# Integer feed-forward and last stage by chunks: part of each moved into the attention loop ahead of it

## Chip, cores, metric

One Trainium2 chip, one core, one launch. The metric is device time in microseconds (us). The engines are named as the profile names them: PE (TensorE, matmuls and transposes), DVE (VectorE), ACT (ScalarE), POOL (GpSimd), SP (SyncE, here a queue of transfers).

## What is computed

Four layers of gated cross-attention, each followed by a feed-forward of its own kind, on `x` of 16 batches x 128 tokens x 128 features. The change touches the second layer's feed-forward (integer weights), the projections of the third layer that follow it, and the last layer's feed-forward (an int8 product). The reference, cut to these:

```python
def _layernorm(x, axis=-1, eps=1e-05):
    m = jnp.mean(x, axis=axis, keepdims=True)
    v = jnp.var(x, axis=axis, keepdims=True)
    return (x - m) / jnp.sqrt(v + eps)
...
    def _L1_ffn_ref(x, ln_gamma, ln_beta, fc1_q, fc1_scales, fc1_bias, fc2_q, fc2_scales, fc2_bias):
...
        residual = x
        mu = jnp.mean(x, axis=-1, keepdims=True)
        var = jnp.mean(jnp.square(x - mu), axis=-1, keepdims=True)
        h = (x - mu) * jax.lax.rsqrt(var + EPS) * ln_gamma + ln_beta
        hf = h.reshape(-1, H)
        w1 = _dequant(fc1_q, fc1_scales, G)
        y = hf @ w1 + fc1_bias
        y = jax.nn.silu(y)
        w2 = _dequant(fc2_q, fc2_scales, G)
        z = y @ w2 + fc2_bias
        return residual + 0.5 * z.reshape(residual.shape)
...
    def _L3_ffn_ref(lhs, rhs):
...
        lhs_scale = _absmax_scale(lhs, (2,))
        rhs_scale = _absmax_scale(rhs, (0,))
        q_lhs = jnp.clip(jnp.round(lhs / lhs_scale), -INT8_MAX, INT8_MAX).astype(jnp.int8)
        q_rhs = jnp.clip(jnp.round(rhs / rhs_scale), -INT8_MAX, INT8_MAX).astype(jnp.int8)
        acc = jax.lax.dot_general(q_lhs, q_rhs, (((2,), (0,)), ((), ())), preferred_element_type=jnp.int32)
        return acc.astype(jnp.float32) * lhs_scale * rhs_scale
...
    x = x + jnp.tanh(g_ffn[1]) * _L1_ffn_ref(_layernorm(x, axis=-1), L1_ffn_ln_gamma, L1_ffn_ln_beta, L1_ffn_fc1_q, L1_ffn_fc1_scales, L1_ffn_fc1_bias, L1_ffn_fc2_q, L1_ffn_fc2_scales, L1_ffn_fc2_bias)
...
    x = x + jnp.tanh(g_ffn[3]) * _L3_ffn_ref(_layernorm(x, axis=-1), L3_ffn_rhs)
```

The integer feed-forward is applied to a layernorm of `x` and norms that again; its "residual" is the first norm, not `x`.

## The kernel before

`x` stays on chip in `X` (token on the partition, 16 batches of 128 features). Every engine has its own program, and the stages stand in it one behind the other: `attention(0)`, `experts`, `attention(1)`, `quantised_mlp` (the integer feed-forward), `attention(2)`, `fixed_point_mlp`, `attention(3)`, `int8_product`. Engines meet only at semaphores, and each takes its instructions strictly in the order in which they are written. A chunk is four batches (512 tokens); there are four chunks.

An attention is one loop over steps `n`, a unit being a batch and four of its sixteen heads, 64 units in all. At step `n` PE multiplies the scores of unit `n` (L687), DVE takes their row maxima (`row_maxima`, L1529); for batch `b` PE transposes the maxima at step 4b+5 (L825), ACT scales them (NMZ or NHL), DVE splits them at step 4b+6 (`low`, L133). Eight steps behind the scores (twelve in attentions 2 and 3) PE forms the shifted scores (L756), ACT the exponential (L1187), PE the values (L770). For each batch there follow a copy by ACT (OC), transposes (L817), reciprocal and product on DVE (REC L1629, ON L1635), a transpose (L834), a copy (OT), the output product (L790), the update of `X` on DVE (L1576, semaphore `x_done`) and its statistics (`mv_done`). In attentions 2 and 3 these are at steps 4b+17 to 4b+26; the last loop step is 86. Between the engines' instructions of a step stand small jobs for other stages, each at a step number that a table at the head of the file gives. POOL sends the split maxima on by DMA (`maxima_rows`).

`quantised_mlp` before: DVE norms batches 0 to 7 twice within attention 1 (`two_norms` in five parts at `NORM_STEPS`), the other eight behind it. PE transposes by chunk (`norm_transposes`, L643), ACT applies gamma and beta (L1244), DVE splits into a high and a low half (`parts`, L1775 and L1776), PE multiplies twice by FC1 (L973, L974), ACT takes silu (L1254), PE multiplies by FC2 (`second`, L997; every such fp32 matmul stands as two in the trace). DVE adds the residual (L1789) and the bias (L1792) to all of `X`, then each chunk's product (L1799), and takes statistics. Then nine transposes of weights for a later stage (L986, copies L1264). Only when all four chunks are through does `attention(2)` begin with its own front: inverse root of 16 batches, a mask reduction over the rows (`keep`, L1545), normalising of two chunks (L1500), transposes (L662), halves, query products (L632 to L634), copies by ACT (`projected`, L1092) and the low half by DVE (L1372). SP puts these queries to memory and loads the first batches' stacks back (L403, L405, L375; batches 1 and 3 by POOL's `first_stacks`). The first scores wait for that.

`int8_product` before, all behind attention 3: DVE quantises the weights, normalises 16 batches (L1440), takes the row maxima (L1933), scales and rounds by chunk (L1938, L1940); PE transposes (L1053) and multiplies (L1061); DVE scales by column and by row and adds to `X` (L1949, L1954); SP stores each chunk (L472).

An inverse root is 12 dependent DVE instructions (`inverse_root`, L1430 to L1436); `order` makes each wait for the one ahead of it.

## Time and profile before

| | us |
|---|---|
| three runs | 894.03, 894.06, 896.59 |
| median | 894.06 |
| the profiled execution, its own time | 891.96 |
| its span | 889.8 |

Busy shares of the span: PE 76%, DVE 78%, ACT 59%, POOL 23%. A stage's limit can't be read from these, since the stages differ. The integer feed-forward with the front of attention 2 lies from 484 to 541 us in the span, attention 3 from 768 to 863, the last stage from 863 to the end. An instruction's row gives start and duration, engine and line, and in brackets the idle time ahead of it with what ended it.

### The profile page before, as it was taken

The numbers are of one execution on the slowest core, as the hardware profiler recorded it, in microseconds if no ns is written. First come the engines' busy times: TensorE is split into PE (matmuls) and PEld (weight loads), VectorE is DVE, ScalarE is ACT, GpSimd is POOL, SyncE is SP. The second block draws the span as 40 slices with busy tenths as digits, with TensorE's granted clock in tenths as the row PEclk, the third lists the DMA queues.
The fourth block names the chain that finished last, engine by engine and source line by source line (L and its number), as shares of the span: only waits on it lengthen the run. The fifth ranks groups of instructions, "written<-read, shape, count | busy, mean of one in ns | idle before, by whom it ended". The sixth has DMA issues, their size and how long they took to land.

```text
span 889.8 us, 22499 instructions
## 1 busy us (share of the span) xinstructions
PE 678.0 (76%) x8636; PEld 522.6 (59%) x8636; DVE 696.5 (78%) x1850; ACT 523.3 (59%) x931; POOL 206.4 (23%) x270
## 2 busy tenths in 40 slices
PE   0588897799999999799877855999959005588862
PEld 0366686567777777577765645888844005367641
DVE  6898777787797979887896865776587997777758
ACT  2355786799999999556545521665526212176641
POOL 3640286000000010005500003332310400344310
PEclk9999999899999999989998877999988556699995
DMA  6485320000000010043301002223010000223201
GB/s 232 136 259 159 96 62 12 15 1 1 2 2 21 12 31 14 12 136 94 85 17 25 1 1 72 75 75 85 18 25 1 0 0 0 72 57 75 45 3 47
DMA packets 90715, 46.19 MB, mean 52 GB/s; under 512 B 72809, under 2 KB 87570, under 8 KB 90226
## 3 DMA queue, kind: packets, MB, share of 16 engines
q1 hardware_dynamic: 83874, 38.22, 15.6%
q0 software_dynamic: 6736, 6.55, 2.5%
q8 instruction: 69, 1.13, 0.5%
q14 instruction: 36, 0.29, 0.1%
HBM read 30.80 MB, written 16.65 MB: 53 GB/s over the span
## 4 chain that ended last, share of the span: by engine, by line
PE 49%; DVE 30%; issue 10%; ACT 6%; DMA 3%; SPq 2%; POOL 0%; ACTq 0%; DVEq 0%; POOLq 0%
PE bank L632 6%; PE bank L633 6%; PE bank L634 6%; PE bank L770 5%; PE bank L687 4%; DVE NM L1529 4%; PE bank L756 4%; PE bank L817 2%; PE bank L1016 2%; PE bank L686 2%; PE bank L997 2%; PE bank L755 2%; PE bank L758 1%; PE bank L790 1%; DMA SQ<-qscr 1%
## 5 line engine op out<-in xcount | busy, mean ns | idle before, releaser
L1187 ACT ACTIVATE PR<-bank 128x512 f32<-128x512 f32 x256 | 151.4, 592 | 121.1 <-PE bank L758 66.1
L1529 DVE TENSOR_REDUCE NM<-bank 128x4 f32<-128x512 f32 x256 | 172.5, 677 | 33.0 <-PE bank L687 31.2
L687 PE MATMUL bank<-SK,SQ 128*128 128x128 f16 x1024 | 116.6, 230 | 25.6 <-DVE NM L1529 13.7
L756 PE MATMUL bank<-SQ,SK 128*128 128x128 f16 x1024 | 132.5, 221 | 0.5 <-ACT PR L1187 0.5
L133 DVE SCALAR_TENSOR_TENSOR REGION<-REGION,HS 128x512 f16<-128x512 f32 x144 | 104.2, 762 | 28.0 <-ACT REGION L1216 27.3
L1209 ACT ACTIVATE REGION<-bank,EXPERTS 128x512 f32<-128x512 f32 x144 | 108.4, 780 | 6.1 <-PE bank L634 5.3
L687 PEld LDWEIGHTS bank<-SK,SQ 128*128 128x128 f16 x1024 | 83.6, 104 | 47.7 <-DVE NM L1529 16.2
L632 PE MATMUL bank<-REGION 128*128 128x128 f16 x576 | 100.0, 221 | 4.2 <-DVE REGION L133 3.9
L1216 ACT ACTIVATE REGION<-REGION,EXPERTS 128x512 f16<-128x512 f32 x144 | 100.5, 727 | 0.0
L633 PE MATMUL bank<-REGION 128*128 128x128 f16 x576 | 99.9, 221 | 0.0
L634 PE MATMUL bank<-REGION 128*128 128x128 f16 x576 | 99.9, 221 | 0.0
L607 POOL DMA_DIRECT2D SQ<-NMR x128 | 69.6, 545 | 115.1 <-DVE NMR L133 103.1
L756 PEld LDWEIGHTS bank<-SQ,SK 128*128 128x128 f16 x1024 | 93.4, 99 | 2.4 <-issue 1.4
L770 PE MATMUL bank<-PR,VAF 128*32 128x128 f32 x2048 | 84.3, 281 | 0.2
L758 PE MATMUL bank<-NHL,SELW 128*128 128x128 f16 x512 | 72.5, 222 | 0.0
L632 PEld LDWEIGHTS bank<-REGION 128*128 128x128 f16 x576 | 56.9, 99 | 10.8 <-DVE REGION L133 7.6
L633 PEld LDWEIGHTS bank<-REGION 128*128 128x128 f16 x576 | 56.9, 99 | 3.2
L770 PEld LDWEIGHTS bank<-PR,VAF 128*32 128x32 f32 x2048 | 47.7, 110 | 16.6 <-ACT PR L1187 1.6
L634 PEld LDWEIGHTS bank<-REGION 128*128 128x128 f16 x576 | 56.9, 99 | 0.0
L632 PE MATMUL bank<-XT,REGION 128*128 128x512 f16 x144 | 55.1, 383 | 1.9 <-ACT REGION L1209 1.9
L633 PE MATMUL bank<-XT,REGION 128*128 128x512 f16 x144 | 55.1, 383 | 0.0
L634 PE MATMUL bank<-XT,REGION 128*128 128x512 f16 x144 | 54.9, 381 | 0.0
(299 smaller groups left out, 1503.7 us busy)
## 6 DMA issues: line engine op xcount, KB each, us to landing
SK<-kscr SPq DMA_DIRECT2D x64, 128.0 KB, 2.6
SQ<-qscr SPq DMA_DIRECT2D x224, 32.0 KB, 2.3
kscr<-PJH SPq DMA_DIRECT2D x32, 128.0 KB, 2.1
qscr<-PJH SPq DMA_DIRECT2D x32, 128.0 KB, 2.1
REGION<-up_w_in SPq DMA_DIRECT2D x3, 768.0 KB, 6.0
REGION<-down_w_in SPq DMA_DIRECT2D x3, 768.0 KB, 6.2
kscr<-PJL SPq DMA_DIRECT2D x16, 128.0 KB, 2.2
qscr<-PJL SPq DMA_DIRECT2D x16, 128.0 KB, 2.1
```

What stands on the lines that cost most here:

```text
L133: return engine.scalar_tensor_tensor(out=dst, in0=src, scalar=scale, in1=hi, op0=ALU.mult, op1=ALU.subtract)
L632: pe.matmul(dst, wh, xh, start=start, stop=False)
L633: pe.matmul(dst, wh, xl, start=False, stop=False)
L634: return pe.matmul(dst, wl, xh, start=False, stop=stop)
L687: mm = pe.matmul(dst[:, cols], SQ[:, slot, j, cols], SK[:, slot, cols], start=L != 2, stop=True)
L756: mm = pe.matmul(dst[:, cols], SK[:, slot, cols], SQ[:, slot, j, cols], start=L != 2, stop=L in NEAR)
L758: mm = pe.matmul(dst[:, cols], SELW[:, NG * j + g, :], NHL[:, b % 2, :], start=False, stop=True)
L770: mm = pe.matmul(bank[4 + b % 2][32 * g:32 * (g + 1), P * j:P * (j + 1)], VAF[:, at:at + 32], PR[:, j, P * g:P * (g + 1)], start=True, sto ...
L1187: act.activation(PR[:, m % 4, :], bank[2 + m % 2][:], ACT.Exp, scale=float(DK) ** -0.5).then_inc(exp_done, 1)
L1209: act.activation(G[:, s, i, :], bank[i][:], ACT.Gelu, bias=EXPERTS[:, e, i:i + 1], scale=EXPERTS[:, e, NI:NI + 1]).then_inc(gelu_done, 1)
L1216: act.activation(GH[:, s, i - 1, :], G[:, s, i - 1, :], ACT.Identity, scale=EXPERTS[:, e, NI + 1:NI + 2]).then_inc(gh_done, 1)
L1529: ins = dve.tensor_reduce(to, bank[n % 2][:].rearrange("p (g t) -> p g t", g=NG), AX.X, ALU.max, negate=True)
```

## The change

**Integer feed-forward.** The second norm is no longer computed from the first: DVE takes both inverse roots from the statistics of `X` in one chain (`two_roots`, 14 instructions), and POOL forms both normalised arrays (`normed_twice`) and adds residual and bias to `X` by chunk (`residual`). Chunks 0 and 1 are transposed at steps 66 and 67 of attention 1, ACT writes high half and full value (`norm_sums`, two activations a chunk), DVE the low half at 68 and 69, and FC1 of chunk 0 runs at step 76. The mask reduction moves to step 46 of attention 1. `quantised_mlp` goes by chunk, and the front of attention 2 for chunks 0 and 1 stands within it; the root of chunks 2 and 3 for attention 2 moves to its step 4.

**Last stage.** The weights are quantised at steps 35 to 38 of attention 3. Chunks 0 and 1 are normalised, scaled and rounded by DVE in small steps from 40 to 70, chunk 2 at 71 to 77. PE transposes and multiplies chunks 0 to 2 at 69 to 82. The products of chunks 0 and 1 are copied by ACT and scaled and added by POOL. Behind the loop stand chunk 3 and the sums of chunks 2 and 3.

```diff
-NORM_STEPS = (51, 53, 55, 57, 59)
+TWO_ROOTS_STEP = 51
+KEEP_STEP = 46
...
+R8_STEP = 37
+ROOT8 = (40, 56, 71)
+NORM8 = (44, 60, 75)
+MAX8 = (48, 64, 76)
+ROUND8 = (50, 66, 77)
+T8, COLS8, Z8 = (69, 71, 80), (70, 72, 81), (72, 73, 82)
+EVAC8 = (74, 75)
...
+            def normed_twice(chunks):
+                for b in range(BC * chunks[0], BC * (chunks[-1] + 1)):
+                    pool.tensor_scalar(XN2[:, b, :], X[:, b, :], MV[:, b, 0:1], R12[:, 1, b:b + 1], ALU.subtract, ALU.mult
+                                       ).then_inc(xn_ready[8], 1)
+            def residual(c):
+                for b in range(BC * c, BC * (c + 1)):
+                    ins = pool.tensor_scalar(XN1[:, b, :], X[:, b, :], MV[:, b, 0:1], R12[:, 0, b:b + 1], ALU.subtract, ALU.mult)
+                order(ins)
+                xc, nc_ = (v[:, BC * c:BC * (c + 1), :] for v in (X, XN1))
+                order(pool.tensor_tensor(nc_, nc_, b2.rearrange("p (o d) -> p o d", o=1).to_broadcast((P, BC, P)), ALU.add))
+                pool.tensor_tensor(xc, xc, nc_, ALU.add).then_inc(x_pre, 1)
+            pool.wait_ge(roots, 1)
+            pool.wait_ge(xt_mm[2], NC)
+            normed_twice((0, 1))
+            residual(0)
+            residual(1)
+            pool.wait_ge(roots, 2)
+            normed_twice((2, 3))
+            residual(2)
+            residual(3)
...
+            pool.wait_ge(r_cp, 2)
+            for c in range(2):
+                pool.wait_ge(z_sb, c + 1)
+                z = ZS[:, c, :].rearrange("p (b d) -> p b d", b=BC)
+                order(pool.tensor_tensor(z, z,
+                                         RSG.rearrange("p (o d) -> p o d", o=1).to_broadcast((P, BC, P)), ALU.mult))
+                for i in range(BC):
+                    ins = pool.tensor_scalar(z[:, i, :], z[:, i, :], LS[:, 0, BC * c + i:BC * c + i + 1], 1.0, ALU.mult, ALU.mult)
+                order(ins)
+                xc = X[:, BC * c:BC * (c + 1), :]
+                pool.tensor_tensor(xc, xc, z, ALU.add).then_inc(z_cols, 1)
...
+                    if L == 1 and n in (66, 67):
+                        pe.wait_ge(max_done, 2 * UNITS)
+                        quantised_transposes(n - 66, bank[n - 66])
+                    if L == 1 and n == 76:
+                        pe.wait_ge(fc_ready, 2)
+                        pe.wait_ge(exp_done, 2 * UNITS)
+                        first(0)
...
+                first(1)
+                pe.wait_ge(x_done, 2 * NB)
+                second(0)
+                block_transposes()
+                second(1)
+                pe.wait_ge(l2_cp, 2)
+                quantised_transposes(2, bank[7])
+                pe.wait_ge(l2_cp, 3)
+                quantised_transposes(3, bank[6])
+                first(2)
+                pe.wait_ge(h_sum, 3)
+                transposes(2, 0, bank[7])
+                second(2)
+                pe.wait_ge(h_sum, NC)
+                queries(2, 0, bank[6])
+                first(3)
+                transposes(2, 1, bank[7])
+                second(3)
+                pe.wait_ge(p_sum, query_job(2, 0) + 1)
+                queries(2, 1, bank[6])
...
+                for dst in (hi, H32[:, c % 2, :]):
+                    ins = act.activation(dst, of[:], ACT.Identity, bias=COLS[:, C_BETA:C_BETA + 1],
+                                         scale=COLS[:, C_GAMMA:C_GAMMA + 1])
+                ins.then_inc(h_sum, 1)
...
+                        norm_sums(2, bank[7])
+                        norm_sums(3, bank[6])
+                    if c == 2:
+                        hi_part(4, 0, bank[7])
+                        query_sums(2, 0, bank[6])
+                hi_part(4, 1, bank[7])
+                query_sums(2, 1, bank[6])
...
+            def two_roots(batches):
+                n = batches.stop - batches.start
+                v, t = (SMALL[:, at:at + 2 * n].rearrange("p (k b) -> p k b", k=2) for at in (0, 32))
+                order(dve.tensor_scalar(v[:, 0, :], MV[:, batches, 1], EPS, None, ALU.add))
+                order(dve.tensor_scalar(v[:, 1, :], MV[:, batches, 1], 1.0 + EPS, EPS * EPS, ALU.mult, ALU.add))
+                newton(v, R12[:, :, batches], t)
+                dve.tensor_scalar(R12[:, 0, batches], R12[:, 0, batches], TG[:, 5:6], None, ALU.mult).then_inc(roots, 1)
...
+            def masked_root(batches):
+                inverse_root(MV, batches)
+                order(dve.tensor_tensor(RSTD[:, batches], RSTD[:, batches], keep[:, batches], ALU.mult))
...
+                    if L == 1 and n == TWO_ROOTS_STEP:
+                        dve.wait_ge(mv_done, NB + 2 * BC)
+                        two_roots(slice(0, 2 * BC))
+                    if L == 1 and n in (68, 69):
+                        norm_lo(n - 68)
+                    if L == 2 and n == 4:
+                        masked_root(slice(2 * BC, NB))
...
-                for part in range(5):
-                    two_norms(NB // 2, NB, part)
-                    if part == 0:
-                        parts(0)
-                        parts(1)
-                for c in range(2, NC):
-                    parts(c)
-                order(dve.tensor_scalar(SCAL[:, 24:25], TG[:, 5:6], 0.5, None, ALU.mult))
-                order(dve.scalar_tensor_tensor(out=flat(X[:]), in0=flat(XN1), scalar=TG[:, 5:6], in1=flat(X[:]),
-                                               op0=ALU.mult, op1=ALU.add))
-                order(dve.tensor_scalar(SMALL[:, 128:256], ROWS[:, R_B2:R_B2 + P], SCAL[:, 24:25], None, ALU.mult))
-                order(dve.tensor_tensor(X[:], X[:],
-                                        SMALL[:, 128:256].rearrange("p (o d) -> p o d", o=1).to_broadcast((P, NB, P)),
-                                        ALU.add))
...
+                    dve.wait_ge(x_pre, c + 1)
+                    dve.scalar_tensor_tensor(out=xc, in0=bank[4 + c % 2][:], scalar=SCAL[:, 24:25], in1=xc,
+                                             op0=ALU.mult, op1=ALU.add).then_inc(f2_out, 1)
+                    dve.wait_ge(f2_out, c + 1)
+                    chunk_stats(c)
...
+                two_roots(slice(2 * BC, NB))
+                update(0)
+                masked_root(slice(0, BC))
+                norm_lo(2)
+                query_norm(0)
+                norm_lo(3)
+                update(1)
+                lo_part(4, 0, bank[7])
+                masked_root(slice(BC, 2 * BC))
+                query_norm(1)
+                query_lo(2, 0)
+                update(2)
+                lo_part(4, 1, bank[7])
+                update(3)
+                query_lo(2, 1)
...
+                    if 0 <= n - ROOT8[c] < 4:
+                        if n == ROOT8[c]:
+                            dve.wait_ge(mv_done, (NL - 1) * NB + first + BC)
+                        root_part(slice(first, first + BC), n - ROOT8[c])
+                    if 0 <= n - NORM8[c] < BC:
+                        int8_normed([first + n - NORM8[c]])
+                    if n == MAX8[c]:
+                        int8_scales(c)
+                    if 0 <= n - ROUND8[c] < BC:
+                        int8_scaled([first + n - ROUND8[c]])
+                    if n == ROUND8[c] + BC:
+                        int8_rounded(c)
+                third = range(2 * BC, 3 * BC)
+                if 0 <= n - ROOT8[2] < 4:
+                    if n == ROOT8[2]:
+                        dve.wait_ge(mv_done, (NL - 1) * NB + 3 * BC)
+                    root_part(slice(2 * BC, 3 * BC), n - ROOT8[2])
+                if n == NORM8[2]:
+                    int8_normed(third)
+                if n == MAX8[2]:
+                    int8_scales(2)
+                if n == ROUND8[2]:
+                    int8_scaled(third)
+                    int8_rounded(2)
...
+                last = range(3 * BC, NB)
+                inverse_root(MV, slice(3 * BC, NB))
+                int8_normed(last)
+                int8_scales(3)
+                int8_scaled(last)
+                int8_rounded(3)
+                update(2, bank[2])
+                update(3, bank[3])
```

How this moves instructions. On DVE between attentions 1 and 2 (`X` is the residual stream, `bank` a PSUM bank, `MV` its statistics, `RSTD` and `R` inverse roots), before:

```order
L1788 TENSOR_SCALAR SCAL<-TG 128x1
L1789 SCALAR_TENSOR_TENSOR X<-REGION,TG,X 128x2048
L1791 TENSOR_SCALAR SMALL<-ROWS,SCAL 128x128
L1792 TENSOR_TENSOR X<-X,SMALL 128x2048
L1799 SCALAR_TENSOR_TENSOR X<-bank,SCAL,X 128x128 x4
L1420 BN_STATS ST<-X 128x6 x4
L1423 BN_AGGR MV<-ST 128x2 x4
```

On the same engine at the same place, now:

```order
L1907 SCALAR_TENSOR_TENSOR X<-bank,SCAL,X 128x512
L1538 BN_STATS ST<-X 128x6 x4
L1541 BN_AGGR MV<-ST 128x2 x4
L1557 TENSOR_SCALAR SMALL<-MV 128x4
L1546 TENSOR_SCALAR RSTD<-SMALL 128x4
L1547 TENSOR_SCALAR RSTD<-RSTD 128x4
L1549 TENSOR_TENSOR SMALL<-RSTD 128x4
L1550 SCALAR_TENSOR_TENSOR SMALL<-SMALL 128x4
L1551 SCALAR_TENSOR_TENSOR RSTD<-SMALL,RSTD 128x4
```

The passes over all of `X` are gone, and a chunk's statistics are followed at once by its own inverse root, whose last three rows stand twice more behind these.

On POOL, from the weights' dequantising to the first stacks of attention 2, before:

```order
L594 TENSOR_SCALAR REGION<-REGION 128x1152 [waits pool_self]
L595 TENSOR_SCALAR REGION<-REGION 128x1152 [waits pool_self]
L596 TENSOR_SCALAR REGION<-REGION 128x1152 [waits pool_self]
L597 TENSOR_TENSOR REGION<-REGION,BLK 128x1152 [waits pool_self]
L375 DMA SQ<-qscr 32x4x128 [waits p_put1,zeroed,p_put0,pv_done]
```

On POOL now, from the second half of the norms on (L621 is `normed_twice`, the others are `residual`):

```order
L621 TENSOR_SCALAR REGION<-X,MV,R 128x128 [waits roots]
L621 TENSOR_SCALAR REGION<-X,MV,R 128x128 x7
L627 TENSOR_SCALAR REGION<-X,MV,R 128x128 x4
L630 TENSOR_TENSOR REGION<-REGION,SMALL 128x512 [waits pool_self]
L631 TENSOR_TENSOR X<-X,REGION 128x512 [waits pool_self]
```

The last three stand once more for chunk 3, and only then the first stacks of attention 2; the same work for chunks 0 and 1 stands ahead of these rows.

On DVE near the end of attention 3, between the reciprocals (REC) of batches 14 and 15, before:

```order
L1629 RECIPROCAL REC<-bank 128x16
L1635 TENSOR_TENSOR ON<-bank,REC 128x128
L1576 SCALAR_TENSOR_TENSOR X<-bank,TG,X 128x128
L1570 BN_STATS ST<-X 128x6
L1590 BN_AGGR MV<-ST 128x2
```

And there now:

```order
L1753 RECIPROCAL REC<-bank 128x16
L2078 TENSOR_SCALAR REGION<-X,MV,RSTD 128x128 x4
L1759 TENSOR_TENSOR ON<-bank,REC 128x128
L2084 TENSOR_REDUCE REGION<-REGION 128x4
L2085 TENSOR_SCALAR REGION<-REGION 128x4
L2086 RECIPROCAL REGION<-REGION 128x4
L1693 SCALAR_TENSOR_TENSOR X<-bank,TG,X 128x128
L2091 TENSOR_SCALAR REGION<-REGION 128x128 x4
L2096 TENSOR_SCALAR REGION<-REGION 128x512
L1687 BN_STATS ST<-X 128x6
L1707 BN_AGGR MV<-ST 128x2
```

Chunk 2's normalising, maxima, scaling and rounding now stand between the attention's own instructions.

## Rows read from the trace of the kernel before

**Rows 1.** Busy time by stretch: start:end, length, then busy (count) of PE, PEld, DVE, ACT, POOL; PEclk, DMA.
```profile
446.00:470.00 24.00, 18.05 (x278) 15.48 (x279) 22.65 (x91) 10.54 (x23) 0.92 (x1) 0.93 0.06 13
484.60:526.30 41.70, 27.91 (x183) 21.79 (x181) 34.16 (x132) 16.90 (x24) 0.00 (x0) 0.83 0.00 1
768.00:812.00 44.00, 34.86 (x478) 26.29 (x478) 35.86 (x96) 23.82 (x49) 18.13 (x34) 0.84 0.30 72
812.00:847.00 35.00, 29.61 (x506) 23.66 (x505) 26.42 (x77) 22.84 (x50) 14.81 (x28) 1.00 0.23 49
862.90:889.80 26.90, 5.28 (x35) 3.46 (x35) 22.28 (x77) 2.60 (x5) 0.00 (x0) 0.52 0.13 39
```

**Rows 2.** Chain that ended last, 484 to 541 us: start, duration, engine, tile, line.
```profile
483.73 0.36 DVE X L1576
...
491.47 1.66 DVE ST L1420 x8
...
523.57 2.30 DVE SMALL L1545
...
540.55 0.27 PE bank L686
```

**Rows 3.** Timeline of ACT and PE between attentions 1 and 2.
```profile
486.30 1.28 ACT L1254 ACT_TABLE_LOAD   x1
...
504.14 0.38 PE L973 MATMUL bank<-XT,FC 128*128 128x512 f16 x1
...
504.77 2.78 ACT L1254 ACTIVATE REGION<-bank,COLS 128x512 f32<-128x512 f32 x4 [1.85 <-PE bank L974]
...
505.87 3.73 PE L997 MATMUL bank<-FC,REGION 128*128 128x128 f32 x32
...
530.06 0.61 PE L632 MATMUL bank<-XT,WAH 128*128 128x512 f16 x1 [0.44 <-DVE XT L1476]
...
532.24 0.77 ACT L1092 ACTIVATE PJ<-bank,COLS,DS 128x512 f32<-128x512 f32 x1
```

**Rows 4.** Groups of POOL's instructions by shape: busy us, mean ns.
```profile
L566 POOL TENSOR_SCALAR REGION<-REGION,SC 128x512 f32<-128x512 f32 x18 | 12.4, 692 | 20.7 <-ACT REGION L1107 20.6
...
L595 POOL TENSOR_SCALAR REGION<-REGION 128x1152 f32<-128x1152 f32 x1 | 4.2, 4204 | 0.1
...
L584 POOL TENSOR_TENSOR FC<-FC,ROWS 128x512 f32<-128x512 f32 x1 | 1.3, 1270 | 0.1
```

**Rows 5.** Timeline of POOL and DVE at places where both work.
```profile
27.96 0.37 POOL L514 TENSOR_SCALAR PR<-PR,SC 128x128 f32<-128x128 f32 x1
...
434.06 3.14 POOL L594 TENSOR_SCALAR REGION<-REGION 128x1152 f32<-128x1152 f32 x1
...
434.74 2.77 DVE L1372 TENSOR_TENSOR PJL<-PJ,PJH 128x512 f16<-128x512 f32 x1 [0.48 <-ACT PJ L1092]
```

**Rows 6.** Timeline of DVE in attention 3.
```profile
844.97 0.28 DVE L133 SCALAR_TENSOR_TENSOR NMR<-bank,NMZ 32x128 f16<-32x128 f32 x1 [0.88 <-ACT NMZ L1151]
...
857.59 0.26 DVE L1629 RECIPROCAL REC<-bank 128x16 f32<-128x16 f32 x1 [2.04 <-PE bank L817]
```

**Rows 7.** Timeline of the last stage on DVE, and of PE there.
```profile
864.07 0.17 DVE L1430 TENSOR_SCALAR SMALL<-MV 128x16 f32<-128x16 f32 x1
...
866.58 4.19 DVE L1440 TENSOR_SCALAR SQ<-X,MV,RSTD 128x128 f32<-128x128 f32 x16
870.80 2.29 DVE L1933 TENSOR_REDUCE SMALL<-SQ 128x16 f32<-128x2048 f32 x1
...
873.62 0.88 DVE L1938 TENSOR_SCALAR SQ<-SQ,SMALL 128x128 f32<-128x128 f32 x4
...
875.02 0.61 PE L1053 MATMUL bank<-IDH,REGION 128*128 128x128 f16 x4 [9.98 <-DVE REGION L1940]
...
885.23 0.68 DVE L1949 TENSOR_TENSOR OC<-bank,REGION 128x512 f32<-128x512 f32 x1
885.95 1.14 DVE L1954 SCALAR_TENSOR_TENSOR X<-OC,SMALL,X 128x128 f32<-128x128 f32 x4
```

More of the change, by code:

```diff
@@ L1795, in quantised_mlp, with update @@
-                for c in range(NC):
-                    dve.wait_ge(f2_mm, c + 1)
-                    for t in range(BC):
-                        b = BC * c + t
-                        ins = dve.scalar_tensor_tensor(out=X[:, b, :], in0=bank[4 + c % 2][:, P * t:P * (t + 1)],
-                                                       scalar=SCAL[:, 24:25], in1=X[:, b, :], op0=ALU.mult, op1=ALU.add)
-                        ins.then_inc(f2_out, 1)
-                    dve.wait_ge(f2_out, BC * (c + 1))
-                    order(stats(X, MV, range(BC * c, BC * (c + 1))))
+                def update(c):
+                    xc = flat(X[:, BC * c:BC * (c + 1), :])
+                    dve.wait_ge(f2_mm, c + 1)
+                    dve.wait_ge(x_pre, c + 1)
[3 more added lines that the diff above has]
+                    chunk_stats(c)
@@ new lines, in query_norm @@
+                def query_norm(c):
+                    for b in range(BC * c, BC * (c + 1)):
+                        normed(2, b)
+                two_roots(slice(2 * BC, NB))
[9 more added lines that the diff above has]
+                query_lo(2, 0)
@@ L1944, in int8_product, with int8_columns, root_part @@
-                dve.wait_ge(r_cp, 2)
-                rsg = RSG.rearrange("p (o d) -> p o d", o=1).to_broadcast((P, BC, P))
-                for c in range(NC):
+            def int8_columns():
+                dve.wait_ge(r_cp, 1)
+                dve.tensor_scalar(RSG, bank[6][:, P:2 * P], TG[:, 7:8], None, ALU.mult).then_inc(r_cp, 1)
+            def root_part(batches, part):
+                y = RSTD[:, batches]
+                if part == 0:
+                    order(dve.tensor_scalar(RV, MV[:, batches, 1], EPS, None, ALU.add))
+                    order(dve.tensor_scalar(y.bitcast(I32), RV.bitcast(I32), 1, None, ALU.logical_shift_right))
+                    order(dve.tensor_scalar(y.bitcast(I32), y.bitcast(I32), -1.0, float(0x5F3759DF), ALU.mult, ALU.add))
+                else:
+                    order(dve.tensor_tensor(RTMP, y, y, ALU.mult))
+                    order(dve.scalar_tensor_tensor(out=RTMP, in0=RTMP, scalar=-0.5, in1=RV, op0=ALU.mult, op1=ALU.mult))
+                    order(dve.scalar_tensor_tensor(out=y, in0=RTMP, scalar=1.5, in1=y, op0=ALU.add, op1=ALU.mult))
@@ new lines, in int8_normed, with int8_scales @@
+            def int8_normed(batches):
+                for b in batches:
+                    ins = dve.tensor_scalar(XN[:, b, :], X[:, b, :], MV[:, b, 0:1], RSTD[:, b:b + 1], ALU.subtract, ALU.mult)
+                order(ins)
+            def int8_scales(c):
+                at = slice(BC * c, BC * (c + 1))
+                order(dve.tensor_reduce(LS[:, 0, at], XN[:, at, :], AX.X, ALU.max, apply_absolute_value=True))
+                order(dve.tensor_scalar(LS[:, 0, at], LS[:, 0, at], 1e-12, 1.0 / 127.0, ALU.max, ALU.mult))
+                order(dve.reciprocal(LS[:, 1, at], LS[:, 0, at]))
@@ new lines, in int8_scaled, with int8_rounded, int8_step @@
+            def int8_scaled(batches):
+                for b in batches:
+                    ins = dve.tensor_scalar(XN[:, b, :], XN[:, b, :], LS[:, 1, b:b + 1], ROUND, ALU.mult, ALU.add)
+                order(ins)
+            def int8_rounded(c):
+                dve.tensor_scalar(flat(XQH[:, BC * c:BC * (c + 1), :]), flat(XN[:, BC * c:BC * (c + 1), :]), ROUND,
+                                  None, ALU.subtract).then_inc(xn_ready[7], 1)
+            def int8_step(n):
+                for c in range(2):
+                    first = BC * c
+                    if 0 <= n - ROOT8[c] < 4:
[22 more added lines that the diff above has]
+                    int8_rounded(2)
```

267 lines of the change are left out of this document (130 added, 137 removed).

## Prediction

> **What bounds the kernel now.** I read the busy times by stretch first [rows 1], because the page's shares mix stages with different limits. The reader is to compare each engine's busy time with the stretch's length. In attention 3 from 812 to 847 us PE is busy 29.61 of 35.0 us, at the full granted clock: PE sets the pace, and DVE, with 26.42, has 8.6 us to spare. Behind the loop, from 862.9 to 889.8, DVE is busy 22.28 of 26.9 and PE 5.28: a DVE chain of single steps. The integer feed-forward, 484.6 to 526.3, is neither: PE 27.91, DVE 34.16, ACT 16.90 of 41.7, each waiting in turn for another. So I read next the chain that ended last there [rows 2]: between the last update of `X` (483.73) and the first scores of attention 2 (540.55) lie 56.8 us through which one chain runs. Of it the mask reduction alone has 2.30, and statistics of a norm 1.66. That chain and the DVE chain at the end are what the change shortens; what it must not do is to stretch the two attentions into which it puts work.
>
> **Attention 1.** DVE loses one norm of eight batches (half of 4.19, 2.1), its statistics (1.66 and the aggregates, about 2.3), one inverse root (864.07 to 866.58, 2.5) and the other norm of eight (2.1), and a root of 12 instructions becomes one of 14 (+0.35); it gains the mask reduction, 2.3 [rows 2, 7]. That is about 6.3 us less on an engine that is busy 22.65 of 24 us at that place [rows 1]; since PE has 18 of these 24 too, I take 2.5 of it as won. At the loop's end ACT gets four activations and PE a first product of 1.7 (504.14 to 505.87) [rows 3], at steps where everything is a chain: +2.5. Sum 0, from -2 to +2.
>
> **Feed-forward and front of attention 2**, the largest term. I follow the new chain from 483.73. ACT's last copy, the table load 1.28 and four silu of 2.78 end near 487.7; the second product of chunk 0 takes 3.73 at full clock [rows 3] and 4.5 at the 0.83 granted there [rows 1], so to about 492; update 0.75 and a chunk's statistics (half of 1.66 and aggregates, 1.2) to 494. Then DVE has `masked_root(0)`: 13 dependent instructions, 0.2 each, 2.6 alone [rows 7]. But from 487.4 (second half of `two_roots`) POOL runs eight norms of 128x128, then four more and two additions for chunk 2, the same for chunk 3. What is POOL's norm? The trace has no subtract-and-multiply there. One multiply with a column scalar took 0.37 for 128x128 and 0.692 for 128x512; a subtract with a maximum took 4.20 for 1152 elements, 3.4 ns each and some 0.3 ahead, which makes 0.74 for 128 [rows 4, 5]. I take 0.74, since the first operation is a subtraction as there. Sixteen of these and four additions of 1.27 [rows 4] are 16.9 us: POOL is busy until 504 at least.
>
> And the two engines get in each other's way: a DVE subtraction of two operands in SBUF took 2.77 while POOL's L594 ran (it ended when that ended, 437.20 against 437.51), against 0.69 without [rows 5]. All operands of a root lie in SBUF. If each of its 13 steps waits out one POOL instruction, it costs 0.74 + 0.17 a step: 12 us in place of 2.6, to 506. The ends around that: if each step ends 0.3 behind POOL's instruction, as in that row, 1.7 more and a gain below of 12; if POOL's norm goes at the rate of L594, 2.5 ns an element and 0.3 ahead, thus 0.62, POOL is through 2 us sooner and the root near 503.5, a gain of 16.5.
>
> By the Trainium skill ("SBUF — State Buffer", "Who interferes with whom") VectorE blocks against GpSimd on the shared ports when its instruction has two SBUF inputs or runs in a two-port mode, and one with a single input outside these modes does not. Three of the root's 13 steps have one such input; by that rule they would run free, the root would take 9.7 and the gain be 16. The row with L594 is of a two-input instruction, so it agrees, and no row here shows a small one-input step beside a POOL instruction.
>
> Behind the root DVE makes chunk 2's low half (0.69, to 507). From there PE and ACT: first product and silu 3.4 (504.14 to 504.77 and 2.78), second product 4.4, a query product 1.3, the same first and second products for chunk 3 (7.8), a query product with its two copies 2.95 (530.06 to 533.01) [rows 3]: 19.85. The first scores then stand at about 526.7 in place of 540.55: **-13.8**. Without any blocking low half 2 is gated by transposes and ACT instead, at 500.2, and the gain is 20.5; that is the upper end. `keep` and the passes over all of `X` are off this chain. On SP the query stores of chunk 0 go out some 9 us ahead of chunk 1's, so that the queue is not late. POOL's `first_stacks` (batches 1 and 3) now stand behind its norms, but end before 526. The nine weight transposes hide under DVE's root.
>
> **Attention 2, step 4:** a root of eight batches in DVE's loop, 2.6; with nothing in it to hide behind I would pay all, with slack none: +1.5 (0 to 2.65).
>
> **Attention 3 and the last stage.** Behind the loop there were 26.9 us [rows 1]. Now chunk 3 alone: root 2.5; norms 1.05 (a quarter of 4.19); maxima and scales a quarter of 2.29 and two small steps, 1.1; scaling and rounding 1.4 (873.62 to 875.02), together 6.1; transposes, ACT's copy, product, about 0.65 each, 1.95; the update 1.86 (885.23 to 887.09) [rows 7]: 9.9, where it was 24.2. **-14.3**; the 2.7 from the last update to the end stay. What is moved costs DVE three times 6.1 and the weights' 1.2, 19.5 us, in small pieces. Of it 11 lie at steps 35 to 63. DVE has 8.6 spare in 35 us, 1.2 for each of seven batches, but its long wait in a batch is only 0.88, for ACT's scaled maxima [rows 1, 6]; so I count 1.6 added a batch, 1.0 absorbed: +4.5 (3.6 to 8). The other 8.5 lie in the tail, where DVE idles 2.04 ahead of a reciprocal [rows 6] but where each insert between reciprocal, product and update lengthens a chain, and where POOL's sums of chunks 0 and 1 block DVE as above: +7.5 (4 to 9). Sum -2.3.
>
> **Sum:** 0 - 13.8 + 1.5 - 2.3 = -14.6, from 891.96 to 877.4 in the profiled execution's own terms (its span is 889.8). The median of the runs, 894.06, lies 2.1 above that execution; so I give 879.5 for a median.
>
> **Rivals.**
> *POOL is fast.* If its norm goes like the multiply, 0.37 [rows 5], POOL is through at 487.4 + 5.9 + 5.1 = 498.5, the root ends by 499 and low half 2 is no longer late: gain 20.5 in place of 13.8, time 872.8. For it: the only 128x128 row. Against: of POOL's rows only multiplies are that quick. The Trainium skill ("GPSIMD Engine Reference", "Engine selection") has GpSimd at roughly line rate with one input and about twice slower with two. L595 with one input took four times as long per element as the multiply, so here the rule holds for one kind alone. Chance 0.25.
> *DVE takes the added work one to one in attention 3.* Then 11 and 8.5 in place of 4.5 and 7.5, with 0.5 more at the queue of maxima: +8, time 887.5. For it: small dependent steps of 0.17 between waits of 0.26 to 0.9 fill no hole exactly. Against: 8.6 us idle. Chance 0.2.
> *Slower: the clock falls in attention 3.* When each batch becomes longer by a DVE chain, PE's busy share falls from 85% towards 73%. In 768 to 812 it was 79% and the granted clock 0.84, between the levels of 1.2 and 2.4 GHz [rows 1]. PE has some 42 us of full-clock work in 812 to 862.9. At 0.84 that is 8 us more, which leaves a gain; at 0.7 it is 18 us: 897.5. It decides from a mean of 0.75 on, 14 us. Against: 0.84 stands where the loop starts behind a stage with little PE work, and in attention 1 the loop ran at 0.93 with 75% busy [rows 1]. Chance 0.05.
> *The change does not do what it says*: if `masked_root` holds even chunk 0's queries behind POOL's whole queue, or last chunk's chain is not shortened because chunk 2 runs over the loop's end (+6), about 885. It is inside the range; chance 0.05.
>
> **How the numbers follow.** The forecast has 0.45, the rivals 0.25, 0.2, 0.05 and 0.05. The forecast's own bounds (12 to 16.5 on the front, 0 to 2.65, 3.6 to 8, 4 to 9, 2 either way on attention 1) give 873 to 887. To hold 8 in 10 the range reaches to most of the fast POOL's case and of the one-to-one case: 867 to 889. About 0.3% of the time, 2.7 us, is what a measurement can tell from no change: faster is below 891.4, slower above 896.7. Of the one-to-one case a quarter may end above 891.4, within no change. So faster 0.90, same 0.05, slower 0.05.
>
> **What would show it.** POOL's 128x128 norm near 0.74, and `masked_root(0)` 12 us long instead of 2.6. From the last update of `X` in attention 1 to the first scores 43 us, not 56.8. In attention 3, DVE's wait for ACT's maxima gone and batches of 5.4 us instead of 5.0. From the loop's end to the span's end 12.6, not 26.9. I am wrong if the root is short and the front still over 40 us, if the attention 3 loop is longer by more than 15 us, or if the granted clock falls below 0.9 in 812 to 862.

## Result and the profile after

| us | before | changed |
|---|---|---|
| runs | 890.37 to 896.59 (4) | 865.05 to 868.70 (4) |
| median | 894.04 | 866.52 |
| profiled execution, its own time | 891.96 | 865.05 |
| its span | 889.8 | 863.2 |

The ratio is 0.9697, 95% interval 0.9657 to 0.9737: 27.5 us faster by the medians, where 14.6 was forecast, and 0.5 below the lower end of the range. A copy of the changed kernel, timed later, gave 867.40 against 893.03 and 0.9717 (0.9703 to 0.9731), just inside the range.

The spans differ by 26.6. Marks that both traces have, mostly the updates of `X` by the attentions' output, cut this into stretches:

| stretch | before | changed | difference | forecast |
|---|---|---|---|---|
| start to first update of `X` in attention 1 (401.18; 399.01) | 401.18 | 399.01 | -2.2 | 0 |
| from there to the last (483.73; 480.86) | 82.55 | 81.85 | -0.7 | 0 |
| to the first scores of attention 2 (row "SK,SQ") | 56.9 | 36.8 | -20.1 | -13.8 |
| to its first update | 34.4 | 35.8 | +1.4 | +1.5 |
| to its last update | 84.0 | 84.0 | 0 | 0 |
| to attention 3's first update | 138.0 | 139.2 | +1.2 | 0 |
| to the update of batch 11 | 54.2 | 58.2 | +3.9 | +4.5 |
| to the update of batch 15 | 10.8 | 14.9 | +4.1 | +7.5 |
| to the end of the span | 27.8 | 13.5 | -14.3 | -14.3 |

The same stretches by engine, in the changed kernel (start:end, length, busy time of PE, PEld, DVE, ACT, POOL, granted clock, DMA), for the front, attention 3 up to batch 11, its tail, and what is behind it; they answer to [rows 1]:

```profile
480.80:517.60 36.80, 28.07 (x185) 22.33 (x185) 24.35 (x93) 19.59 (x30) 22.78 (x28) 0.91 0.11 28
776.60:834.80 58.20, 47.77 (x791) 37.83 (x780) 50.33 (x170) 38.29 (x81) 23.59 (x44) 1.00 0.22 49
834.80:849.70 14.90, 11.02 (x144) 7.99 (x140) 11.13 (x45) 8.60 (x19) 7.39 (x13) 0.84 0.07 19
849.70:863.20 13.50, 1.22 (x8) 0.69 (x8) 9.79 (x37) 0.58 (x1) 1.02 (x1) 0.50 0.20 58
```

And the tail in the kernel before, whose rows did not stand ahead of the prediction:

```profile
851.21:861.97 10.76, 8.95 (x132) 6.13 (x131) 4.69 (x19) 6.40 (x15) 0.86 (x2) 1.00 0.02 3
```

In the front PE is now busy 28.07 of 36.8 us at a granted 0.91, where it had 27.91 of the 41.7 of the feed-forward alone at 0.83 [rows 1], with the front of attention 2 still to come. In the tail DVE went from 4.69 to 11.13 busy, and the granted clock from 1.00 to 0.84.

On POOL in the changed kernel, beside DVE's root of chunk 0 (L621 the norms that are transposed, L627 those of the residual, L630 and L631 the sums):

```profile
484.85 6.21 POOL L621 TENSOR_SCALAR REGION<-X,MV,R 128x128 f32<-128x128 f32 x8 [16.62 <-DVE R L1567]
491.04 3.13 POOL L627 TENSOR_SCALAR REGION<-X,MV,R 128x128 f32<-128x128 f32 x4
494.26 1.27 POOL L630 TENSOR_TENSOR REGION<-REGION,SMALL 128x512 f32<-128x512 f32 x1
495.61 1.27 POOL L631 TENSOR_TENSOR X<-X,REGION 128x512 f32<-128x512 f32 x1
```

On DVE at the same time, from the root's first step to the low half of chunk 2:

```profile
491.94 0.17 DVE L1557 TENSOR_SCALAR SMALL<-MV 128x4 f32<-128x4 f32 x1
492.15 0.28 DVE L1546 TENSOR_SCALAR RSTD<-SMALL 128x4 int32<-128x4 int32 x1
...
493.29 0.29 DVE L1549 TENSOR_TENSOR SMALL<-RSTD 128x4 f32<-128x4 f32 x1
...
494.27 1.28 DVE L1550 SCALAR_TENSOR_TENSOR SMALL<-SMALL 128x4 f32<-128x4 f32 x1
...
495.78 1.12 DVE L1585 TENSOR_TENSOR RSTD<-RSTD,SMALL 128x4 f32<-128x4 f32 x1
496.93 0.73 DVE L1590 TENSOR_TENSOR XT<-REGION,XT 128x512 f16<-128x512 f32 x1
```

POOL's norm takes 0.78, as costed (0.74). But the root is through at 496.90, after 4.96 us and not 12. Beside the norms a step takes 0.16 to 0.29; only the two steps that met a sum (494.26, 495.61) were held, 1.28 and 1.12. And even this length cost almost nothing, as ACT's row for the same chunk shows:

```profile
495.97 0.77 ACT L1366 ACTIVATE REGION<-bank,COLS 128x512 f32<-128x512 f32 x1
```

ACT delivers chunk 2 at 496.74; the low half, which needs both, starts at 496.93.

### The profile page after: what moved, and what is told of

Same layout as the page of the kernel before. It is cut to its first block and busy times, and to the rows that moved or that the text cites. A ratio compares the mean times of both kernels' runs of the same rounds, so it can differ in the third digit from the quotient of the medians.

```text
span 863.2 us, 22549 instructions
## 1 busy us (share of the span) xinstructions
PE 670.8 (78%) x8636; PEld 519.8 (60%) x8636; DVE 682.9 (79%) x1807; ACT 526.8 (61%) x937; POOL 250.9 (29%) x324
## 5 line engine op out<-in xcount | busy, mean ns | idle before, releaser
L743 PE MATMUL bank<-SK,SQ 128*128 128x128 f16 x1024 | 114.5, 227 | 27.7 <-DVE NM L1663 15.8
L688 PEld LDWEIGHTS bank<-REGION 128*128 128x128 f16 x576 | 56.9, 99 | 10.8 <-DVE REGION L143 7.6
L569 POOL TENSOR_TENSOR X<-X,GBO 128x512 f32<-128x512 f32 x8 | 11.3, 1421 | 177.0 <-DVE REGION L1634 176.9
L689 PEld LDWEIGHTS bank<-REGION 128*128 128x128 f16 x576 | 56.9, 99 | 3.2
L690 PEld LDWEIGHTS bank<-REGION 128*128 128x128 f16 x576 | 56.9, 99 | 0.0
L688 PE MATMUL bank<-XT,REGION 128*128 128x512 f16 x144 | 54.9, 381 | 1.9 <-ACT REGION L1330 1.9
L689 PE MATMUL bank<-XT,REGION 128*128 128x512 f16 x144 | 54.8, 381 | 0.0
```

What stands on the lines that cost most here:

```text
L688: pe.matmul(dst, wh, xh, start=start, stop=False)
L689: pe.matmul(dst, wh, xl, start=False, stop=False)
L690: return pe.matmul(dst, wl, xh, start=False, stop=stop)
L743: mm = pe.matmul(dst[:, cols], SQ[:, slot, j, cols], SK[:, slot, cols], start=L != 2, stop=True)
```

## Experiments

The theory after these traces is this: the front was forecast too long because a root of small steps passes POOL's short norms, and the tail because chunk 2's work there found more idle time than costed. The rival: the root is as short as it is by luck of phase, or was never what the scores wait for. The first, second and third experiment are one execution each.

**What holds DVE, by itself.** Blocks behind the last update, on scratch:

```diff
...
+                for k, kind in enumerate(BLOCKS):
+                    ins = dve.memset(go, 1.0)
+                    ins.then_inc(roots, 1)
+                    if k < 5:
+                        for i in range(2):
+                            order(dve.tensor_scalar(v, MV[:, 0:4, 1], EPS, None, ALU.add))
+                            newton(v, y, t)
+                            order(dve.tensor_tensor(y, y, v, ALU.mult))
...
```

> The changed kernel with 15 blocks behind its last update, each begun by DVE and ended when both engines are through. DVE runs 26 small dependent steps (two masked roots on scratch) in blocks 1 to 5, six 128x512 subtractions of two SBUF operands in 6 to 10, twelve 128x128 norms in 11 to 15; beside it POOL runs nothing, eight 128x128 norms (subtract, multiply), two 128x1152 additions of a constant, two 128x1152 norms, five 128x512 sums of two operands. The prediction's reason (each step waits out one POOL instruction): beside the eight norms of 0.78 the 26 steps take 8 x 0.95 + 18 x 0.2 = 11.2 us instead of 5.2, beside five sums of 1.27 some 10.8. Its rival, read from the changed kernel's trace (steps beside norms 0.16 to 0.29 each, three steps beside sums 1.1 to 1.3): beside norms at most 0.1 a norm, 6 us in all, beside the two long norms and the additions as little; beside sums one step of about 1.1 for each sum until they end, 26 steps in 9 to 10 us. For the 128x512 subtractions, alone 0.62 to 0.69 each, the prediction's row says 3 us beside an addition; the rival has no number for them beside the short norms.

POOL in the blocks with small DVE steps (eight norms, two additions, two long norms, five sums):

```profile
870.80 6.26 POOL L692 TENSOR_SCALAR REGION<-REGION,MV,RSTD 128x128 f32<-128x128 f32 x8 [5.27 <-DVE REGION L2181]
877.38 6.24 POOL L696 TENSOR_SCALAR REGION<-REGION 128x1152 f32<-128x1152 f32 x2 [0.31 <-DVE REGION L2181]
888.41 8.50 POOL L699 TENSOR_SCALAR REGION<-REGION,MV,RSTD 128x1152 f32<-128x1152 f32 x2 [4.80 <-DVE REGION L2181]
900.92 6.13 POOL L703 TENSOR_TENSOR REGION<-REGION 128x512 f32<-128x512 f32 x5 [4.02 <-DVE REGION L2181]
```

The longest DVE steps in each of these four blocks:

```profile
873.69 0.29 DVE L1572 TENSOR_SCALAR REGION<-REGION 128x4 int32<-128x4 int32 x1
...
877.43 3.11 DVE L1571 TENSOR_SCALAR REGION<-REGION 128x4 int32<-128x4 int32 x1
880.58 3.06 DVE L1572 TENSOR_SCALAR REGION<-REGION 128x4 int32<-128x4 int32 x1
...
888.64 4.06 DVE L1572 TENSOR_SCALAR REGION<-REGION 128x4 int32<-128x4 int32 x1
892.96 3.61 DVE L1575 SCALAR_TENSOR_TENSOR REGION<-REGION 128x4 f32<-128x4 f32 x1
...
900.95 1.26 DVE L1571 TENSOR_SCALAR REGION<-REGION 128x4 int32<-128x4 int32 x1
902.25 1.18 DVE L1572 TENSOR_SCALAR REGION<-REGION 128x4 int32<-128x4 int32 x1
```

Beside eight norms the 26 steps end at 875.97, 5.34 after they began, against 5.18 alone (865.12 to 870.30). The rival to the prediction's reason was right on the short norms and on the sums (five steps held, one for each), and wrong on the long instructions: each addition and each norm of 1152 columns holds a step for nearly its whole time. So the row on which the prediction rested [rows 5] was true, but it does not carry over to a norm of 128 columns. Beside the 128x512 subtractions of DVE it was POOL that gave way: eight norms took 8.74 there instead of 6.26, and the subtractions 0.6 each as alone.

**By length and kind.**

```diff
+BLOCKS = [("none", 0, 1)] + [("norm", n, 1024 // n) for n in (128, 192, 256, 384, 512)] + [
+    ("sum", n, 1536 // n) for n in (128, 192, 256, 384, 512)] + [("scale", 128, 12), ("scale", 512, 4), ("scale", 1024, 2)]
```

> Blocks as in the first experiment, with 26 small dependent DVE steps in each (5.2 us alone), and POOL with norms (subtract, multiply) of 128, 192, 256, 384 and 512 columns, sums of two operands of the same lengths, and one multiply by a column scalar of 128, 512 and 1024. The first experiment showed 26 steps unblocked beside norms of 128 columns (0.78 each), and one step held for nearly the whole instruction by norms of 1152 (4.06, 3.61 of 4.25) and sums of 512 (1.18 of 1.23). If the length of the instruction decides: norms and sums of 128 hold nothing above 0.12, those of 512 a step each for about their time, and the border shows between. If the kind decides (sums hold always, norms only when long), sums of 128 hold steps for their 0.4 each as well: eleven or twelve held steps, 26 steps in 8 us or more.

DVE's longest steps beside norms of 192 (0.99 each on POOL) and 512 (2.06), a sum of 128 (0.41) and of 512 (1.23), a multiply of 128 (0.35) and of 1024 (1.11):

```profile
878.75 0.36 DVE L1569 TENSOR_TENSOR REGION<-REGION 128x4 f32<-128x4 f32 x1
...
897.73 0.64 DVE L1570 SCALAR_TENSOR_TENSOR REGION<-REGION 128x4 f32<-128x4 f32 x1
...
902.79 0.37 DVE L1569 TENSOR_TENSOR REGION<-REGION 128x4 f32<-128x4 f32 x1
...
935.26 1.18 DVE L1567 TENSOR_SCALAR REGION<-REGION 128x4 int32<-128x4 int32 x1
943.33 0.31 DVE L1571 SCALAR_TENSOR_TENSOR REGION<-REGION 128x4 f32<-128x4 f32 x1
...
957.10 1.04 DVE L1569 TENSOR_TENSOR REGION<-REGION 128x4 f32<-128x4 f32 x1
```

Length alone doesn't decide: sums and multiplies hold a step for nearly their whole time at every length tried, twelve sums of 128 twelve steps. A norm up to 512 columns holds a step for a fraction, at most 0.5 of its 2.06. Between 512 and 1152 columns a norm changes its manner; where was not tried.

**The root as long as forecast.**

```diff
                 update(0)
+                for _ in range(3):
+                    inverse_root(MV, slice(0, BC))
                 masked_root(slice(0, BC))
```

> The changed kernel with the inverse root of chunk 0 computed three times more ahead of masked_root(0), so that the root lasts about as long as the prediction had it: 36 steps of 0.2, 7.2 us and what POOL's sums add, 0 to 2. If the prediction was wrong only in the length of the root, the first scores of attention 2 come 7 to 9 us later than in the changed kernel, 43.7 to 45.7 after the last update of X in attention 1 instead of 36.7, near its 43. If the front is bound elsewhere (the first scores wait for queries in memory, or PE is late anyway), they come less than 4 later.

All the roots together now took 14.1 us (491.13 to 505.26), near the forecast's 12. The low half of chunk 2 began 24.1 after the last update of `X` (481.24) instead of 16.1, and the scores came 45.7 after it instead of 36.8, at the upper end of what was expected. The forecast's chain was the right one; had the root been as slow as it had it, the front would have been too.

**POOL's sums in short pieces.**

```diff
...
-                pool.tensor_tensor(xc, xc, nc_, ALU.add).then_inc(x_pre, 1)
...
+                for b in range(BC * c, BC * (c + 1)):
+                    ins = pool.tensor_tensor(X[:, b, :], X[:, b, :], XN1[:, b, :], ALU.add)
+                ins.then_inc(x_pre, 1)
...
```

> The changed kernel with each of POOL's sums of 128x512 as four of 128x128, in the feed-forward and in the last stage. If short instructions let DVE pass: masked_root(0) 2.7 to 3.2 us instead of 5.0, but the first scores within 0.5 of 36.8, since chunk 2's low half then waits for ACT; in attention 3's tail chunk 2's scaling and rounding are no longer held (1.26 and 1.37 against 0.87 and 0.43), so the stretch from batch 11's update to the last is 13.6 instead of 14.9 and the whole 1.3 faster. If sums hold DVE at any length, nothing changes beyond 0.5, or it is slower by POOL's longer work.

The end of the root and the low half, in this kernel's DVE timeline:

```profile
494.69 0.44 DVE L1556 SCALAR_TENSOR_TENSOR RSTD<-SMALL,RSTD 128x4 f32<-128x4 f32 x1
495.17 0.38 DVE L1590 TENSOR_TENSOR RSTD<-RSTD,SMALL 128x4 f32<-128x4 f32 x1
497.25 0.69 DVE L1595 TENSOR_TENSOR XT<-REGION,XT 128x512 f16<-128x512 f32 x1 [1.70 <-ACT REGION L1371]
```

The root took 3.2 (492.35 to 495.55), DVE then waited 1.70 for ACT, and the front stayed at 36.7: of the 4.96 some 2 were free. Luck of phase does change the root: in the other runs with the front as changed it took 2.54 to 4.93, by how many sums it met. But where it took 3.7 or less the low half waited 1.2 to 2.4 for ACT instead. The tail went from 14.9 to 13.7 as expected, but POOL's longer sums now reached into the root of chunk 3, and the stretch to the end went from 13.5 to 14.9. In all 0.971 (0.9672 to 0.9749): no gain.

**The feed-forward alone**, the last stage as before:

```diff
...
-                    if L == NL - 1:
-                        int8_step(n)
...
-            int8_rest()
+            int8_product()
...
```

> The feed-forward and the front of attention 2 as changed, the last stage as before. If the parts add up as the two traces read: attention 3 takes 65.0 us from its first to its last update of X again, not 73.1, and 27.8 from there to the end, not 13.5; the whole stands 6.2 above the changed kernel, 21 below the kernel before. If the last stage's part gains what the prediction said (2.3), it is 2.3 above the changed kernel.

0.9775 (0.9752 to 0.9797), 873.41 against 893.43. Attention 3 took 64.8 from its first to its last update and 27.9 to the end; the front 36.8. So the front with what else the feed-forward changes is worth 20.0, and the last stage another 6 to 7 (to 866.52 or 867.40, timed apart from this run; by the ratios 5 to 7), not 2.3.

**Chunk 2 behind the loop.**

```diff
...
+                inverse_root(MV, slice(2 * BC, NB))
+                for c in (2, 3):
+                    batches = range(BC * c, BC * (c + 1))
+                    int8_normed(batches)
+                    int8_scales(c)
+                    int8_scaled(batches)
+                    int8_rounded(c)
...
```

> The changed kernel with all of chunk 2's work of the last stage behind attention 3 (one root for chunks 2 and 3). Behind the loop it costs a norm, scales, scaling, rounding: +3.5 us, 17.0 from the last update of X to the end instead of 13.5. The question is what it takes off the tail of attention 3, from batch 11's update to the last, 14.9 us in the changed kernel and 10.8 before. If chunk 2's small steps cost there nearly what they last (the prediction: 8.5 us of work, 7.5 paid), the tail loses 4 and the sum is even or better; if DVE's idle time there took most of it, the tail loses 1 to 3 and the kernel is 0.5 to 2.5 slower than the changed one.

The tail was 11.25, 3.6 less; the stretch to the end 19.8 instead of the 17.0 expected. The joint root took 4.2 there instead of 2.3 for chunk 3 alone, with one step held 1.12 by a sum, and the two updates ran one behind the other. In all 0.9747 (0.9716 to 0.9779); the changed kernel's 0.9697 and its copy's 0.9717 are lower, but the intervals overlap, so that the loss is not settled. Chunk 2's inserts cost the tail 3.6 for 6.1 of DVE time in the first profile.

**Without POOL's sums in the tail.** The kernel leaves out POOL's multiplies, scalings and additions for chunks 0 and 1.

```diff
...
-                pool.tensor_tensor(xc, xc, z, ALU.add).then_inc(z_cols, 1)
+                pool.memset(region(8192 + P * c, 4), 0.0).then_inc(z_cols, 1)
```

> The changed kernel without POOL's sums at the end of attention 3: the last stage's product isn't added to X for batches 0 to 7 (left out). DVE, PE and ACT do all they did. In the profiles of the changed kernel and its copy the stretch from batch 11's update to the last is 14.89 and 16.69, where it was 10.76 before the change; beside POOL's sums chunk 2's four norms take 1.02 or 1.97, its scaling 1.26 or 2.98, its rounding 1.37 or 0.51, alone 1.06, 0.87 and 0.43. If these waits are the tail's varying part, it is now 13.2 to 13.6 and the whole 1.3 to 3 faster than the changed kernel; the rest, about 2.6, is chunk 2's own 6.1 of work, of which 3.5 then went beside other engines. If the clock (granted 0.84 and 0.80 there) makes the tail longer, it stays above 14.5 without the sums.

The tail was 13.5. In the changed kernel's trace and in that of its copy it is 14.9 and 16.7; chunk 2's norms, scaling and rounding on DVE show why, first in the changed kernel:

```profile
841.40 1.02 DVE L2078 TENSOR_SCALAR REGION<-X,MV,RSTD 128x128 f32<-128x128 f32 x4
...
844.09 1.26 DVE L2091 TENSOR_SCALAR REGION<-REGION 128x128 f32<-128x128 f32 x4
845.38 1.37 DVE L2096 TENSOR_SCALAR REGION<-REGION 128x512 f16<-128x512 f32 x1
```

then in the copy:

```profile
842.13 1.97 DVE L2078 TENSOR_SCALAR REGION<-X,MV,RSTD 128x128 f32<-128x128 f32 x4
...
845.74 2.98 DVE L2091 TENSOR_SCALAR REGION<-REGION 128x128 f32<-128x128 f32 x4
848.76 0.51 DVE L2096 TENSOR_SCALAR REGION<-REGION 128x512 f16<-128x512 f32 x1
```

The same instructions meet POOL's in another phase and are held 1.3 or 3.1 us in sum, and that is what the tail exceeds 13.5 by. The granted clock was below 1.00 in all three (0.84, 0.80, and 0.87 without the sums), and the tail was short without the sums all the same. The whole was 865.48, 1.0 below the changed kernel and 1.9 below the copy, ratio 0.969 (0.967 to 0.971), whose interval overlaps with both.

**Another order in the front.**

```diff
...
                 second(0)
-                block_transposes()
+                quantised_transposes(2, bank[7])
                 second(1)
...
                 first(2)
+                pe.wait_ge(h_sum, 3)
+                transposes(2, 0, bank[7])
+                first(3)
...
```

> The changed kernel with another order in the integer feed-forward: chunk 2's transposes right behind the second product of chunk 0, chunk 3's behind that of chunk 1, the first product of chunk 3 ahead of the second of chunk 2, the queries of chunk 0 between them, the nine weight transposes last; DVE splits chunk 2 ahead of masked_root(0). If the front is bound as read (the first scores stand 19.85 behind chunk 2's low half, which waits for ACT behind transposes that stand behind the second product of chunk 1): low half 2 at 12 instead of 16.8 after the last update of X in attention 1, first scores at 31 to 32 instead of 36.8, the whole 5 faster than the changed kernel. If the query of chunk 0 has to pass through memory first (9.7 from its low half to the scores in the changed kernel, of which some 7 are the way), the gain is 3 or less.

The front was 33.7, 3.1 less, and missed the 31 to 32: DVE's four norms of chunk 0 now stood beside POOL's sums and took 3.27. Not all of the 3.1 is the order's. The last of the four second products was short here, but also with chunk 2 behind the loop, where the front is the changed kernel's. First the changed kernel, then that run, then this one:

```profile
509.89 5.47 PE L1100 MATMUL bank<-FC,REGION 128*128 128x128 f32 x32 [2.05 <-ACT REGION L1376]
...
510.60 3.84 PE L1098 MATMUL bank<-FC,REGION 128*128 128x128 f32 x32 [2.05 <-ACT REGION L1377]
...
510.20 3.74 PE L1100 MATMUL bank<-FC,REGION 128*128 128x128 f32 x32
```

The granted clock over these rows was 0.69, 1.00 and 1.00. In the last two runs it was low earlier, 0.59 and 0.62 at some 17 to 21 us after the last update of `X`. So the same code had a front of 36.8 in one profile and 35.5 in another, and against 35.5 the order is worth 1.8. What sets the place of the low clock was not tried. The ratio, 0.9693 (0.9651 to 0.9735), cannot be told from the changed kernel's.

**With the sums later**, in the kernel with the other order, and timed beside the copy of the changed kernel:

```diff
...
-            residual(2)
-            residual(3)
+            residual((2, 3))
...
```

> The kernel with the other order in the feed-forward, and POOL's sums of chunks 2 and 3 behind the norms of both. In the run with the order alone the four DVE norms of chunk 0 took 3.27 beside two sums, not 1.1, and the front was 33.7. If what holds DVE are the sums and not the short norms, these norms take 1.1 to 1.3 now, the queries of chunk 0 come 2 earlier, and the front is 31 to 32.5; the sums then hold two to four steps of the root of chunk 1. The whole 4 to 5 below the changed kernel run beside it. If short norms hold DVE's norms as well, the front stays at 33 to 34.

> The changed kernel itself, as the measure for the run beside it and of what varies from run to run: 0.967 to 0.973 of the kernel before. Stretches that the change doesn't touch (up to the first update of X in attention 1, 399.0 to 401.8 in the profiles so far; from the first scores of attention 3 to its first update, 28.8 to 32.6) vary by some us again; the front stays at 36.8 within 0.2.

The norms took 1.11, as expected. But the sums, now four in a row, held the root of chunk 1, which took 5.1 (502.61 to 507.72) and not 2.6, and PE waited 2.31 for the norms behind it, where it had waited 1.18 with the order alone. So the transposes of these norms came no earlier, 26.2 after the last update of `X` against 26.1. Behind them the granted clock was low, the last second product took 4.80 at 0.77, and the front was 35.3, not 31 to 32.5. The whole: 865.50 against 867.40 for the copy, 0.9688 (0.967 to 0.9707) against 0.9717 (0.9703 to 0.9731), about 0.2% better, with intervals that overlap by a little: unclear. The copy's front was 36.8 again; the untouched stretch up to attention 1's first update was 399.4 in the copy and 401.5 here.

## Why the prediction was wrong

**The front's last wait was found, its cause mis-sized; this is the step that failed.** "If each of its 13 steps waits out one POOL instruction, it costs 0.74 + 0.17 a step: 12 us in place of 2.6, to 506." Measured: 4.96, two steps held by sums (1.28 and 1.12), eleven by norms for 0.1 or nothing. The price came from [rows 5], an addition of 1152 columns; the experiments show that this one holds DVE and that a 128-column norm does not. The price per collision depends on POOL's kind and length, and the row was taken for a kind and a length that it did not show. That is 6.3 of the 12 us missed. One bound was also added up wrongly: with a norm of 0.62 thirteen steps take 10.3, so that the root ends near 504.3 and the gain is 15.4, not 16.5.

**The rest of that chain held.** From the low half's end (497.66) to the first scores (517.59) it took 19.9, forecast 19.85. This is close only as a sum: the two second products in it took 3.84 and 5.47, each costed 4.4. The upper end for a root that blocks nothing, 20.5, is where the result lies. So the gain of the rival with a fast POOL came by luck, without its reason: the norm took 0.78 and not 0.37.

**The rule weighed there.** By the Trainium skill ("SBUF — State Buffer", "Who interferes with whom") I let the three one-input steps run free. They do not: the two `TENSOR_SCALAR` rows at 877.43 and 880.58 with one input each were held 3.11 and 3.06. That section of the Trainium skill names `tensor_scalar` among those that can enter a two-port mode, so this agrees with it and refutes my reading. The "whole instruction" for which, by the same section of the Trainium skill, one engine blocks the other agrees with sums, multiplies and long norms (1.18 of 1.23, 1.04 of 1.11, 4.06 of 4.25), not with the short norms, where the measurement decides.

**Tail of attention 3: +7.5 forecast, +4.1 in the profile** (+5.9 in the copy's). The bounds, 4 to 9, hold. I let idle time take too little: chunk 2 costs 3.6 for 6.1 of work, of which POOL's sums are 1.3 in that execution; chunk 1's rest cost about 0.5 (11.25 against 10.76 with chunk 2 away). That is 3.4 of the 12 missed.

**What came out as worked.** Attention 3 up to batch 11 +3.9 (forecast 4.5): DVE was busy 10.6 longer there, and its waits for ACT's maxima fell from 10.3 in sum to 4.7. They did not go altogether, as the forecast had it. Behind the loop -14.3, as the sum of its steps had it. The stretch with the root at step 4 of attention 2 +1.4 (1.5), not tried by itself. In attention 1 the loop gained 0.7 (0); another 2.2 arose ahead of any changed instruction, and the same stretch ends between 399.4 and 401.8 in the ten other profiles of kernels whose code is the same there, so this is chance. Of the +1.2 ahead of attention 3's first update 0.9 lie behind the first scores, where the granted clock was 0.81 before and 0.70 now in the second ten microseconds. Seven other profiles with the same code show 139.2 to 139.6 for the stretch too; with a single profile of the kernel before, it is not shown whether that is chance.

**The rivals.** DVE did not take the added work one to one: 8.1 more for 19.5. The clock stayed at 1.00 where attention 3 is long; it fell to 0.84 only in the tail, for 14.9 us, far from the point at which it would decide. A slow POOL that lets DVE pass was no case at all; its gain stood under the name of a fast POOL, with 0.25 and 872.8. The range reached 5.8 below that, and the tail's 3.4 with the 2.9 up to attention 1's end, mostly chance, took up more. That the time lies 0.5 outside is thus partly luck, as the copy inside shows; that the term was mis-sized is not.

## What to carry to other kernels

When work goes to POOL beside a chain of small DVE steps, price the collision by POOL's own kind and length: here sums and multiplies held one DVE step each for nearly all their time, a subtract-and-multiply norm of up to 512 columns for about a quarter of it at most, one of 1152 for nearly all. Then ask whether the held chain is the one that the next engine waits for: 2 us of holding were free, because ACT came no earlier. And where two uncertain waits give the same time by different reasons, put the free case into the range with the chance of all its reasons.

## What the runs showed that was not expected

- A norm on POOL of 128 columns (0.78) held a small DVE step for at most 0.12 in the blocks and 0.21 in the kernels' fronts, one of 1152 columns for up to 3.9, while sums and multiplies held at every length tried.
- The holding works both ways: beside DVE's 128x512 subtractions eight POOL norms took 8.74 instead of 6.26.
- The tail of attention 3 has two lengths, 14.9 to 15.0 (three profiles) and 16.7 (four), by the phase in which POOL's sums meet four DVE norms.
- The stretch from the first scores of attention 3 to its first update took 28.8 (the kernel before) to 32.6; the granted clock in the second ten microseconds there was 0.81 in the shortest and 0.53 in the longest. What sets this was not tried.
